# Forward and backward aggregates of a graph layer: two float32r parts in place of three bf16 parts, with the count blocks widened on ScalarE

### What is the reference?

```python
col, row = ei[0], ei[1]                       # edges with one self loop per node
ew = inv_sqrt(out_deg)[row] * inv_sqrt(in_deg)[col]
mf = (x @ W_f.T)[row] * ew[:, None]           # 128 columns
y_forward = segment_sum(mf, col, num_segments=n_nodes)
mb = (x @ W_b.T)[col] * ew[:, None]           # 128 columns
y_backward = segment_sum(mb, row, num_segments=n_nodes)
x = layernorm(x + concatenate([y_forward, y_backward], axis=-1) + bias_param)
```

### What does the change do?

`h` is cut into two float32r parts by VectorE alone (`halve_both`), and every aggregate matmul has 256 moving columns in place of 384. A float32r matmul takes float32r weights, so ScalarE copies each group of seven bf16 count blocks (128 x 896) to one of four float32r buffers (`wide`), and the spares to another (`wide_spare`); TensorE waits for the copy, and the copy waits until TensorE has freed the buffer. The landing buffers for the DMAs become three (`SLOT3`) in place of six, and are freed by the copy instead of by the matmul. The reduce takes two parts instead of three. ScalarE's other work of the stage (square roots for the norm, evacuation of the transposes) is placed between the copies.

```diff
--- before.py
+++ after.py
...
-    def forth_and_back(self, h, now, w_g, bias):
+    def forth_and_back(self, h, two, w_g, bias):
         nc = self.nc
         with ExitStack() as c:
...
-            ring = Ring(self, c, "fb")
-            rest = sb("rest", [P, 2, 7, F], FP32)
-            first, lacking, second, third = sem("first"), sem("lacking"), sem("second"), sem("third")
+            wide = Both(self, c, "fb", 2 * P)
+            ident = sb("ident", [P, P], FP32R)
+            ident_made = sem("ident_made")
             xT = sb("xT", [P, 2, 2, P], FP32)
             both = sb("both", [P, 2, 2, H], FP32)
             xt = sb("xt", [P, 4, F], FP32)
...
                 return range(1) if static(p) and p == NP - 1 else range(2)
...
             @block.sync
             def _(sp):
-                ring.begin(sp)
+                wide.begin(sp)
                 def body(p, q, u):
                     m = len(members(p))
-                    ring.load_d1(sp, p * 2, p, m)
-                    ring.load_d2(sp, p * 2 + 1, p, m)
+                    wide.load_d1(sp, p * 2, p, m)
+                    wide.load_d2(sp, p * 2 + 1, p, m)
                 self.over_pairs(sp, body)
...
                 def collect(p, w):
                     for o in members(p):
                         n = p * 2 + o
-                        ring.await_tile(dve, p * 2 + w, p, o, len(members(p)), back=(w == 1))
-                        dve.tensor_reduce(both[:, o, w, :], sums[:, 2 * w + o, 0:3 * H].rearrange("p (k h) -> p h k", k=3),
+                        wide.await_sums(dve, p * 2 + w, o, len(members(p)), w == 1)
+                        dve.tensor_reduce(both[:, o, w, :], sums[:, 2 * w + o, 0:F].rearrange("p (k h) -> p h k", k=2),
                                           AX.X, ALU.add).then_inc(taken[w], 1)
...
-                for k, s in enumerate(CUT):
-                    dve.wait_ge(first, k + 1)
-                    if k >= 2:
-                        dve.wait_ge(second, k - 1)
-                    dve.tensor_tensor(rest[:, k % 2, :, :].rearrange("p t (w c) -> p t w c", w=2), chunk(s), part(s, 0),
-                                      ALU.subtract).then_inc(lacking, 1)
-                    dve.wait_ge(second, k + 1)
-                    dve.wait_ge(lacking, k + 1)
-                    dve.tensor_tensor(part(s, 2), rest[:, k % 2, :, :].rearrange("p t (w c) -> p t w c", w=2), part(s, 1),
-                                      ALU.subtract).then_inc(third, 1)
+                dve.tensor_copy(ident[:, :], self.ident[:, :]).then_inc(ident_made, 1)
+                for s in range(SLOTS):
+                    wide.halve_both(dve, h, two, s)
...
             @block.scalar
             def _(act):
-                act.activation(part(CUT[0], 0), chunk(CUT[0]), ACT.Copy).then_inc(first, 1)
-                for k, s in enumerate(CUT):
-                    if k + 1 < len(CUT):
-                        act.activation(part(CUT[k + 1], 0), chunk(CUT[k + 1]), ACT.Copy).then_inc(first, 1)
-                    act.wait_ge(lacking, k + 1)
-                    act.activation(part(s, 1), rest[:, k % 2, :, :].rearrange("p t (w c) -> p t w c", w=2), ACT.Copy
-                                   ).then_inc(second, 1)
-
-                def tail(p, q, u):
+                wide.begin_act(act)
+
+                def root(p):
                     for o in members(p):
-                        n = p * 2 + o
-                        norm.root(act, n, o)
-                    for o in members(p):
-                        n = p * 2 + o
-                        act.wait_ge(turned, n + 1)
-                        act.activation(xT[:, o, :, :], pT[:, o, 0:2 * P].rearrange("p (h m) -> p h m", h=2), ACT.Copy
-                                       ).then_inc(xT_ready, 1)
+                        norm.root(act, p * 2 + o, o)
+
+                def keep(p, o):
+                    act.wait_ge(turned, p * 2 + o + 1)
+                    act.activation(xT[:, o, :, :], pT[:, o, 0:2 * P].rearrange("p (h m) -> p h m", h=2), ACT.Copy
+                                   ).then_inc(xT_ready, 1)
                 def body(p, q, u):
+                    m = len(members(p))
+                    late = wide.spares_after(p * 2)
+                    if not late:
+                        wide.widen_spares(act, m * P)
+                    for s in (1, 2):
+                        wide.widen_d1(act, p * 2, s, m)
                     if not static(p) or p >= 1:
-                        tail(p - 1, 1 - q, u - 1 + q)
-
+                        root(p - 1)
+                    for s in (3, 4):
+                        wide.widen_d1(act, p * 2, s, m)
+                    if late:
+                        wide.widen_spares(act, m * P)
+                    wide.widen_d1(act, p * 2, 5, m)
+                    if not static(p) or p >= 1:
+                        keep(p - 1, 0)
+                    for o in range(m):
+                        wide.widen_d2(act, p * 2 + 1, o, (0,))
+                        wide.widen_spares(act, P)
+                        wide.widen_d2(act, p * 2 + 1, o, (1,))
+                        if o == 0 and (not static(p) or p >= 1):
+                            keep(p - 1, 1)
+                        wide.widen_d2(act, p * 2 + 1, o, (2, 3, 4, 5))
+                    if not static(p) or p < NP - 1:
+                        wide.widen_d1(act, p * 2 + 2, 0, 1 if static(p) and p == NP - 2 else 2)
+
+                wide.widen_d1(act, 0, 0, 2)
                 self.over_pairs(act, body)
-                tail(NP - 1, 0, NP // 2)
+                root(NP - 1)
+                keep(NP - 1, 0)
             @block.tensor
             def _(pe):
-                ring.begin_pe(pe)
+                wide.begin_pe(pe)
+                pe.wait_ge(ident_made, 1)
...
-                    own = [now[:, bass.ds(p * 2 + o, 1), :].rearrange("p a c -> p (a c)") for o in range(m)]
-                    ring.multiply_d1(pe, p * 2, [sums[:, o, :] for o in range(m)], now, [(0, 3 * H)], at,
-                                     loops=[a[:, 0:3 * H] for a in own],
-                                     third=third if static(p) and p == 0 else None)
+                    own = [two[:, bass.ds(p * 2 + o, 1), :, :, :].rearrange("p a w k c -> p (a w) (k c)") for o in range(m)]
+                    wide.forth(pe, p * 2, [sums[:, o, 0:F] for o in range(m)], two, at, ident[:, :], [a[:, 0, :] for a in own])
                     if not static(p) or p >= 1:
                         pe.wait_ge(taken[1], p * 2)
                     later = {t - (NT - 7): f for t, f in at.items() if t >= NT - 7}
-                    ring.multiply_d2(pe, p * 2 + 1, [sums[:, 2 + o, :] for o in range(m)], now, [(3 * H, 6 * H)], later,
-                                     loops=[a[:, 3 * H:6 * H] for a in own])
+                    wide.back(pe, p * 2 + 1, [sums[:, 2 + o, 0:F] for o in range(m)], two, later, ident[:, :],
+                              [a[:, 1, :] for a in own])
...
-class Ring:
...
+class Both(Wide):
+    def at(self, v):
+        return v * 12 - (6 if static(v) and v == 2 * NP - 1 else 0)
+    def turn_of(self, v, k):
+        return (k + (2 if static(v) and v == 2 * NP - 1 else 0)) % HALVES
+    def free(self, sp, v, s, each, before):
+        if s >= SLOT3:
+            sp.wait_ge(self.widened, self.at(v) + (s - SLOT3 + 1) * each)
+        elif not static(v) or v >= 1:
+            sp.wait_ge(self.widened, self.at(v - 1) + (s + SLOT3 + 1) * before)
+    def load_d1(self, sp, v, p, m):
         pair = self.k.d1[bass.ds(p, 1), :, :, 0:m * P].rearrange("a p t c -> (a p) t c")
         for s in range(SLOTS - 1):
+            self.free(sp, v, s, m, 2)
             for lo, hi in ((0, 4), (4, 7)):
+                sp.dma_start(self.slot[:, s % SLOT3, lo:hi, 0:m * P], pair[:, s * 7 + lo:s * 7 + hi, :]
+                             ).then_inc(self.came[s % SLOT3], 16)
+            if s == self.spares_after(v):
+                self.load_spares(sp, pair)
+    def load_d2(self, sp, v, p, m):
         for s in range(3 * m):
+            self.free(sp, v, s, 2, m)
+            rows = self.k.d2[bass.ds(p * 2 + s // 3, 1), :, :, :].rearrange("a p s c -> (a p) s c")
             for u in range(2):
                 g = 2 * (s % 3) + u
+                sp.dma_start(self.halves(s)[:, u * 7:u * 7 + 7, :], rows[:, g * 7:g * 7 + 7, :]
+                             ).then_inc(self.came[s % SLOT3], 16)
             if s % 3 == 0:
+                self.load_spares(sp, rows)
+    def widen_to(self, act, v, k, a):
+        act.wait_ge(self.wide_free, self.at(v) + k + 1)
+        act.activation(self.wide[:, self.turn_of(v, k), :, :], a, ACT.Copy).then_inc(self.widened, 1)
+    def widen_d1(self, act, v, s, m):
+        act.wait_ge(self.came[s % SLOT3], v * 64 + (s // SLOT3) * 32 + 32)
+        for o in range(m):
+            self.widen_to(act, v, s * m + o, self.slot[:, s % SLOT3, :, o * P:(o + 1) * P])
+    def widen_d2(self, act, v, o, steps):
```

(135 more changed lines are left out.)

### What did one profiled run look like?

One profiled execution on the slowest core, in us unless ns is written; L12 is line 12 of the kernel. 1 busy time (PEld: TensorE's weight loads), 2 busy tenths in 40 slices (PEclk: granted clock), 3 DMA queues, 4 the chain that ended last, 5 costly groups with the idle time before them and its releaser, 6 DMA issues. The chain is left out here.

```text
span 6454.2 us, 103419 instructions
## 1 busy us (share of the span) xinstructions
PE 5411.2 (84%) x28907; PEld 4057.9 (63%) x28908; DVE 2800.8 (43%) x6573; ACT 2852.9 (44%) x4051; POOL 1267.7 (20%) x1171
## 2 busy tenths in 40 slices
PE   1155777777568888879998999899997999998999
PEld 0134665656445555558886888788885566666887
DVE  7965666666659999830002000222223221223111
ACT  0024555555427777735554555455554000003655
POOL 5607777777300000000000000000000000000010
PEclk9998999999789999989999999999998999998999
DMA  5414444444214555543333333333332566664554
GB/s 145 81 45 132 137 137 137 142 136 138 76 45 170 199 199 199 200 108 120 119 120 105 121 120 121 113 114 117 120 119 90 183 203 195 205 202 133 168 169 141
DMA packets 723544, 891.15 MB, mean 138 GB/s; under 512 B 239127, under 2 KB 568323, under 8 KB 717170
## 3 DMA queue, kind: packets, MB, share of 16 engines
q1 hardware_dynamic: 669394, 740.52, 36.8%
q0 software_dynamic: 54048, 149.34, 7.9%
HBM read 697.58 MB, written 192.05 MB: 138 GB/s over the span
## 5 line engine op out<-in xcount | busy, mean ns | idle before, releaser
L2265 PE MATMUL la_sums<-two,la_wide 128*128 128x512 f32 x6174 | 1567.7, 403 | 39.6 <-ACT la_wide L2199 39.6
L2265 PEld LDWEIGHTS la_sums<-two,la_wide 128*128 128x128 f32 x6174 | 1146.4, 189 | 266.8 <-issue 40.7
L2199 ACT ACTIVATE la_wide<-la_slot 128x896 fp32r<-128x896 bf16 x882 | 782.3, 943 | 504.0 <-PE la_sums L2265 416.2
L501 POOL DMA_INDIRECT at_rows<-tab_z,at_rec x832 | 894.9, 1076 | 455.9 <-issue 378.8
L1332 PE MATMUL fi_sums<-fi_comp,fi_hot 128*128 128x400 bf16 x3136 | 599.6, 334 | 86.2 <-DVE fi_comp L1280 86.0
L694 PE MATMUL at_sums<-at_rows,at_w_e 128*128 128x257 f32 x2432 | 619.5, 412 | 41.6 <-ACT at_w_e L655 41.5
L694 PEld LDWEIGHTS at_sums<-at_rows,at_w_e 128*128 128x128 f32 x2432 | 487.4, 206 | 151.1 <-issue 79.5
L1280 DVE TENSOR_SCALAR fi_comp<-fi_ramp,fi_vt 128x800 bf16<-128x800 f16 x1568 | 563.2, 424 | 0.0
L2281 PE MATMUL gg_sums<-two_g,gg_wide 128*128 128x512 f32 x2058 | 481.0, 392 | 20.0 <-ACT gg_wide L2199 15.6
L1332 PEld LDWEIGHTS fi_sums<-fi_comp,fi_hot 128*128 128x128 bf16 x3136 | 281.5, 98 | 332.9 <-DVE fi_comp L1280 163.0
L1304 ACT ACTIVATE fi_s<-fi_sums 128x800 bf16<-128x800 f32 x392 | 333.4, 851 | 318.3 <-PE fi_sums L1332 318.3
(11 more groups left out here) (299 smaller groups left out, 7147.5 us busy)
## 6 DMA issues: line engine op xcount, KB each, us to landing
la_slot<-d SPq DMA_DIRECT2D x432, 256.0 KB
la_slot<-d SPq DMA_DIRECT2D x432, 192.0 KB
d<-fi_s SPq DMA_DIRECT2D x49, 1568.0 KB, 5.9
d<-fi_t SPq DMA_DIRECT2D x49, 1536.0 KB, 6.0
fb_slot<-d SPq DMA_DIRECT2D x294, 224.0 KB
gg_slot<-d SPq DMA_DIRECT2D x294, 224.0 KB
at_keys<-key_row SPq DMA_DIRECT2D x104, 512.0 KB, 4.0
fb_slot<-d SPq DMA_DIRECT2D x144, 256.0 KB
```

What stands on the lines that cost most here:

```text
L501: pool.indirect_dma_start(out=rows[:, s, j, :], out_offset=None, in_=table, in_offset=bass.IndirectOffsetOnAxis(ap=rec[:, s, j, 0:1], axis=0),
L2199: act.activation(self.wide[:, k % HALVES, :, :], a, ACT.Copy).then_inc(self.widened, 1)
L2265: last = self.nc.tensor.matmul(sums[o], self.wide[:, (s * m + o) % HALVES, v, :], two[:, t, :, :].rearrange("p k f -> p (k f)"), start=(t ...
```

### What were the times without the change?

| | us |
|---|---|
| time before, median of 3 (lowest, highest) | 6456.38 (6447.95, 6462.25) |
| profiled execution: its time, its span | 6455.83, 6454.2 |
| PE busy over the span | 5411.2 (84%) |
| PEld (weight loads of TensorE) busy | 4057.9 (63%) |
| DVE busy | 2800.8 (43%) |
| ACT busy | 2852.9 (44%) |
| POOL busy | 1267.7 (20%) |
| the stage of the change, from its first cut of `h` to its last reduce | 4975.3 to 5857.1 |

### Did it help?

Change in run time: -1.6%.

The kernel takes 6349.87 us after the change (median of 4, 6347.75 to 6352.4) against 6457.78 us before in the same comparison: a ratio of 0.9835, 95% interval 0.9818 to 0.9852, so 108 us saved (1.7%, clear of the spread of the runs) of the 176 us forecast. The time lies at the very slow end of the forecast's range of 6230 to 6350 us.

The account below looks back on a forecast made before the run. TensorE was taken to bound the stage, with ScalarE nearly equal after the change; 160 us saved over 24 pairs plus 15 us at the start made 175 us, 6281 us; predicted 6280 us, within 6230 to 6350, faster with 0.93.

Parts of the forecast that it names:

- TensorE's time: Per pair in mid-stage: 196 matmuls of 256 columns in 22 to 23.5 us, with transposes and products 25 to 26.5 us.
- The feared way to slower: Aggregate matmuls: each takes one 0.19 us float32 weight load, 40 us a pair, 6570 us; no separate chance given.
- The start: Before the first backward matmul: fourteen VectorE passes of 2.02 us, 28 us, so the first pair ends about 15 us earlier.
- the term for waits: Per pair: 2 us added for TensorE and ScalarE handing four buffers to each other and faster DMAs through three landing buffers.
- the forecast's 28 us: Time of a pair after the change, waits included, against 34.7 us before; 24 x 6.7 = 160 us saved.
- the rise from 201 to some 255 GB/s: DMA loads in the stage: the rate must rise this far, from a 0.62 to a 0.8 share, from three landing buffers.

### Why was the prediction right in direction and too high in size?

- **What made the kernel faster: fewer moving columns.** TensorE was the limit, busy for all of the stage at 34.7 us a pair of node tiles. With 256 instead of 384 columns its own work falls to about 27 us a pair (27.6 us a pair at 98% busy in the run in which one square root was moved so that nothing stops it). With 384 columns put back and all else of the change kept, the kernel took 6480.7 us (one run), against 6349.9 us with 256 and some 6456 us before: without the narrower matmul the change saves nothing.
- **TensorE's time (forecast 25 to 26.5 us a pair) was about right: 26.4 us by the distance of its matmuls, 27 us busy in that run.** Scaling the 512-column float32r matmul gave 0.113 us for 256 columns; measured 0.120 us, so 196 x 0.120 + 2.9 = 26.4 us. The cost is one column a cycle plus a fixed part: 226.6, 173.5 and 120 ns at 512, 384 and 256 columns are each 13 ns above columns/2.4 GHz.
- **The feared way to slower did not come.** The forecast's rival was that 256 columns no longer cover a float32 weight load of 0.19 us, so that each matmul takes as long as a load. The loads last 0.192 us in the trace and yet the matmuls come every 0.120 us: the loads overlap. For bf16 the load was 0.098 us. The Trainium skill ("TensorE: Matmul & The Clock Gate", "Weight-path perf modes") says that the fast weight load leaves float32 out and is about 2x quicker as measured on trn2; the two durations here agree.
- **The start was undervalued.** Forecast: the first pair ends 15 us earlier, from fourteen VectorE passes of 2.02 us. Measured: first cut to first backward matmul 26.9 instead of 49.1 us, 22 us earlier. The seven casts among them took 1.09 us each, not 2.02; the seven subtractions took the 2.02 us.
- **The step that failed is the term for waits: "2 us of waits", 28 us a pair.** It measured 30.9 us. Over 24 pairs the saving is 89 us, not 160: 71 us short, 7 of them given back by the start. The 2 us were a lump for the handing of buffers and the DMAs, and the wait that counted was not in it. ScalarE takes its instructions in order, and between its copies of count blocks stand two square roots for the norm, one for each tile of the pair. VectorE measures the second tile only when it has the first tile's root, and needs some 2.6 us for that. So ScalarE stood still for 2.65 us before the second root with the next copies behind it, and TensorE ran out of blocks for 2.59 us. (The first root itself came late, 2.56 us by VectorE's wait, because copies stood ahead of it.) The Trainium skill ("TensorE: Matmul & The Clock Gate", "Architectural detail") calls ScalarE's queue strictly first in, first out; this trace agrees, since the next copies, for which TensorE had freed all four buffers when it stopped, did not pass the waiting root.
- **The stop cost more than its length.** The granted clock was 1.00 before it, 0.65 over the 3.2 us and 0.80 over the 3.0 us after it, 1.7 us more by an estimate from those rows; over mid-stage it was 0.94. Measured, in the run that loads only four of the seven blocks: after like stops of 2.15 us the next stop came 28.8 us later where the clock stayed at 1.00 and 30.2 us later where it fell, 1.4 us. The forecast had no term for this.
- **Shown by removing that wait alone.** With the second root behind the next four copies the kernel took 6266.5 us, and with only VectorE's order changed, so that both tiles are measured before the first root is awaited, 6265.0 us: 84 us less than the changed kernel, at 27.6 and 27.9 us a pair and a clock of 1.00. That is the forecast's 28 us, and it accounts for the whole shortfall of 70 us. That the pair comes out at the forecast's 28 us is in part luck: TensorE takes 27 us where 25 to 26.5 stood, and with that wait gone the others cost it some 0.5 us where 2 stood.
- **The DMAs were not the limit.** The forecast named three landing buffers and the rise from 201 to some 255 GB/s as sources of waits (by its own 28 us a pair it is 201 x 34.7/28 = 249 GB/s). With four of the seven blocks of each load the kernel still took 6325.1 us (one run) and the wait for the variance was still 2.64 us; with the wait removed the same buffers took 253 GB/s. The loads had a share of about 25 us. It seems to come from ScalarE's waits, ahead of the roots, for the spares, the separately loaded blocks of the last seven source tiles (23.4 us in all, 2.0 with the smaller loads); that was not tested alone.

In the kernel before, the same wait could be seen but cost nothing, as ScalarE had nothing else to do. Its timeline shows the two roots of a pair, its waits (us in total, times, longest us) those of the stage:

```profile
5112.68 0.29 ACT L2463 ACTIVATE fb_std<-fb_mean_var,eps 128x1 f32<-128x1 f32 x1 [21.36 <-DVE fb_mean_var L2454]
5115.61 0.29 ACT L2463 ACTIVATE fb_std<-fb_mean_var,eps 128x1 f32<-128x1 f32 x1 [2.64 <-DVE fb_mean_var L2454]
...
ACT fb_std L2463 <- DVE fb_mean_var L2454: 594.3, 49, 28.1
...
DVE fb_rstd L2456 <- ACT fb_std L2463: 17.7, 49, 0.4
```

And in the changed kernel: VectorE now waits for the roots, TensorE for the copies (19.5 us of it once, at the start), and ScalarE, some 2.65 us a pair, for the variance:

```profile
PE fb_sums L2395 <- ACT fb_wide L2329: 84.9, 29, 19.5
DVE fb_rstd L2445 <- ACT fb_std L2452: 75.9, 49, 3.8
ACT fb_std L2452 <- DVE fb_mean_var L2443: 69.2, 26, 5.3
```

### What carries over to other kernels?

When an idle engine is given work on the critical path, go through every wait that already stands in its queue: each wait that was harmless now holds up what follows it, and work in front of it delays those who wait for its result. Look for a chain that goes back and forth (VectorE, ScalarE, VectorE, ScalarE) and split it, by measuring both tiles first or by moving the second link behind work that is ready. Give a stop of TensorE a price beyond its length where the rows show a lower clock after it.

### What did the runs show of the hardware beyond expectation?

- A float32r matmul costs a fixed 13 ns beyond one column a cycle (226.6, 173.5, 120 ns at 512, 384, 256 columns, clock 1.00), the bf16 one of 384 columns 162.5 ns, 2.5 ns beyond. The Trainium skill ("TensorE: Matmul & The Clock Gate", "Back-to-back issue gap") gives columns/2.4 + 2.5 ns as the gap of a single matmul apart from a stream; the bf16 stream here agrees with it, the float32r one does not, and the measurement decides.
- A cast of float32 to float32r of the same 128x1792 elements took 1.09 us into the new layout (halves of 128 columns) and 2.02 us into that of the layer behind (rows of 256). Why was not tried.
- Short stops of TensorE were mostly followed by a lower granted clock, and their length alone did not decide it: in the changed kernel after 23 of 24 stops of 2.1 to 3.1 us (0.65 over 3.2 us after the one of 2.59 us), with four of the seven blocks of each load after 18 of 24, of which most lasted the same 2.15 us as stops that left it at 1.00.
